# Mid-layer accumulators packed into one PSUM bank, and the small operand of VectorE's long products moved to the freed bank

### What is the reference?

```python
h = conv1x1(h, q1_w, q1_b)              # 32 channels -> 4 ("mid"), for all pixels
h = jax.nn.relu(h)
h = jnp.squeeze(conv1x1(h, q2_w, q2_b)) # 4 -> 1: the image of tokens
...
scores, idx = jax.lax.top_k(sim, 16)    # two halves, 8 heads, 64 keys each
index = (idx[0][..., :, None] + idx[1][..., None, :] * 64).reshape(..., 256)
score = (scores[0][..., :, None] + scores[1][..., None, :]).reshape(..., 256)
final_scores, pk_idx = jax.lax.top_k(score, 16)
final_indices = jnp.take_along_axis(index, pk_idx, axis=-1)
final_scores = jax.nn.softmax(final_scores, axis=-1)
ind = final_indices + offsets           # one row of 2 x 64 per token, head and k
k = jnp.einsum('bnhk,bnhkd->bnhd', final_scores, keys_table[ind])
v = jnp.einsum('bnhk,bnhkd->bnhd', final_scores, values_table[ind])
```

### What does the change do?

The mid layer's weights become 48 columns wide (16 zeros, the 16 weights, 16 zeros), and pixel chunks 0 to 3 and 4 to 7 take different 32-column windows of them, so that chunk c+4 lands in the 16 rows that chunk c leaves zero. All sums stay in bank 0, with the same eight matmuls of 512 columns a layer; the copy behind them is 512 wide in place of 1024, and the matmuls behind that are four in place of eight. Bank 1 is free and holds 512 words a partition for VectorE: the index steps, the places and the high indices of the ranking (128 words each), and up to three pieces' weights of 16 words, copied there shortly before they are used. The four 128x2048 products and compares of each ranking now read one operand from PSUM, and so do the products of pieces 2, 8, 9, 10 and 13 in the steady groups (2, 6 and 10 in group 1's pass; the tail's pieces as before). Some 128x128 steps of the ranking read and write PSUM as well. `q2c` is loaded by eight small DMAs in place of one. Lines that only carry the new width or drop the second bank's declarations are cut.

```diff
...
+QW = 3 * GB * MID
...
-    q2m = np.kron(np.eye(4), np.vstack([np.kron(np.eye(GB), np.ones((MID, 1))), one((16, GB))]))
+    q2m = np.kron(np.eye(8), np.kron(np.eye(GB), np.ones((MID, 1))))
...
-        w2_now, w1_now, q_now = sb("w2_now", C), sb("w1_now", P), sb("q_now", C)
-        q_all = sb("q_all", (L + 1) * C)
+        w2_now, w1_now, q_now = sb("w2_now", C), sb("w1_now", P), sb("q_now", QW)
+        q_all = sb("q_all", (L + 1) * QW)
...
-        q1_s, q2_s, q2b_s, q2blk = sb("q1_s", MID), sb("q2_s", 1), sb("q2b_s", 1), sb("q2blk", 16)
+        q1_s, q2_s, q2b_s, q2blk = sb("q1_s", MID), sb("q2_s", 1), sb("q2b_s", 1), sb("q2blk", C)
...
+        weights_seq = sem("weights_seq")
...
-        N_EARLY, N_LOADS = 6, 11
+        N_EARLY, N_LOADS = 13, 11
...
+        STEPS, PLACE, HIGH, WEIGHTS = 0, HE * K, 2 * HE * K, 3 * HE * K
+
+        def dve_words(at, dims, rows=(0, P)):
+
+            return strided(ps, BANK + at, dims, rows)
...
             loads = [(cst[:, :], const), (w2_all[:, :], w2s), (b2_all[0:2 * C, :], b2), (w2q_s[0:C + 1, 0:(2 * L + 1) * P], w2q),
-                     (q1_s[0:C + 1, :], q1t), (q2_s[:, :], q2c), (b1_all[0:1, :], b1), (q2b_s[:, :], q2b),
+                     (q1_s[0:C + 1, :], q1t)] + \
+                    [(q2_s[r:r + 16, :], q2c[r // 32 * 32:r // 32 * 32 + 16, :]) for r in range(0, P, 16)] + \
+                    [(b1_all[0:1, :], b1), (q2b_s[:, :], q2b),
...
                 for c in range(8):
-                    q = c % 4
-                    ins = mm(ps[32 * q:32 * q + 32, c // 4, :], weights, pix[:, c * BANK:(c + 1) * BANK],
+                    q, o = c % 4, 16 * (1 - c // 4)
+                    ins = mm(ps[32 * q:32 * q + 32, 0, :], weights[:, o:o + C], pix[:, c * BANK:(c + 1) * BANK],
...
-                mid_layer(q_now[:, :], False).then_inc(q_full, 1)
+                mid_layer(q_now, False).then_inc(q_full, 1)
...
-                for c in range(8):
-                    q = c % 4
-                    mm(ps[32 * q:32 * q + 32, c // 4, 0:16], zero[:, 0:C], zero[:, 0:16], start=True, stop=False,
+                for q in range(4):
+                    mm(ps[32 * q:32 * q + 32, 0, 0:16], zero[:, 0:C], zero[:, 0:16], start=True, stop=False,
...
-                mid_layer(q_all[:, L * C:(L + 1) * C], True).then_inc(pe_step, 1)
+                mid_layer(q_all[:, L * QW:(L + 1) * QW], True).then_inc(pe_step, 1)
...
-                for i in range(8):
-                    ins = mm(ps[:, 6, i * 16:(i + 1) * 16], mid[:, i * P:(i + 1) * P], q2blk[:, :])
+                for i in range(4):
+                    ins = mm(ps[:, 6, i * C:(i + 1) * C], mid[:, i * P:(i + 1) * P], q2blk[:, :])
...
-                copy(q_now[:, :], q_all[:, l * C:(l + 1) * C]).then_inc(staged, 1)
+                copy(q_now[:, :], q_all[:, l * QW:(l + 1) * QW]).then_inc(staged, 1)
...
-                copy(mid[:, :], ps[:, 0:2, :].rearrange("p a b -> p (a b)"), ACT.Relu).then_inc(act_step, 1)
+                copy(mid[:, 0:BANK], bank(0), ACT.Relu).then_inc(act_step, 1)
...
-            def piece(k, turn, last=False):
+            def weights_near(ks, seq):
+
+                seq.add(v.tensor_copy(dve_words(WEIGHTS, [(1, len(ks) * K)]), wts[:, ks[0] * K:(ks[-1] + 1) * K]))
+                seq.so_far(dve)
+                return {k: dve_words(WEIGHTS + i * K, [(1, K), (0, P)]) for i, k in enumerate(ks)}
+
+            def piece(k, turn, last=False, weights=None):
                 slot = k % RING
+                if weights is None:
+                    weights = strided(wts, k * K, [(1, K), (0, P)])
...
                     rows = strided(ring, slot * K * P, [(P, K), (1, P)])
-                    v.tensor_tensor(rows, rows, strided(wts, k * K, [(1, K), (0, P)]), ALU.mult).then_inc(piece_seq, 1)
+                    v.tensor_tensor(rows, rows, weights, ALU.mult).then_inc(piece_seq, 1)
...
-                steps, posf, code, whole, base, behind, place, found, row = [
+                code, whole, base, behind, found, row = [
...
-                    for i in (0, 1, 2, 3, 0, 2, 1, 3, 2)]
+                    for i in (1, 2, 0, 1, 2, 1)]
+                place = dve_words(PLACE + mine.start, [(1, n * K)])
...
-                lo, hi = HE * K + mine.start, 3 * HE * K + mine.start
+                lo = HE * K + mine.start
...
-                seq.add(v.tensor_scalar(vi[:, hi:hi + n * K], iu[:, HE * K + mine.start:HE * K + mine.stop], float(NK), None, ALU.mult))
+                seq.add(v.tensor_scalar(dve_words(HIGH + mine.start, [(1, n * K)]), iu[:, HE * K + mine.start:HE * K + mine.stop],
+                                        float(NK), None, ALU.mult))
...
-                at = HE * NC + mine.start
-                v.tensor_tensor(strided(sims2, at + 1, by_head), strided(vi, lo + 1, by_head), strided(vi, lo, by_head), ALU.subtract)
-                seq.add(v.tensor_copy(strided(sims2, at, [(K, n)]), strided(vi, lo, [(K, n)])))
+                v.tensor_tensor(dve_words(STEPS + mine.start + 1, by_head), strided(vi, lo + 1, by_head), strided(vi, lo, by_head),
+                                ALU.subtract)
+                seq.add(v.tensor_copy(dve_words(STEPS + mine.start, [(K, n)]), strided(vi, lo, [(K, n)])))
...
                     ins.then_inc(top_ready, 1)
-                seq.add(v.tensor_copy(posf, pos[:, mine]))
+                seq.add(v.tensor_copy(place, pos[:, mine]))
...
                 hot3 = strided(oneh, 0, [(K * K, n), (K, K), (1, K)])
-                place_of = strided(sims2, HE * NC + HE * K + mine.start, [(1, n * K), (0, K)])
+                place_of = dve_words(PLACE + mine.start, [(1, n * K), (0, K)])
...
                 seq.so_far(dve)
-                seq.add(v.tensor_tensor(hot3, hot3, strided(sims2, at, [(K, n), (0, K), (1, K)]), ALU.mult))
+                seq.add(v.tensor_tensor(hot3, hot3, dve_words(STEPS + mine.start, [(K, n), (0, K), (1, K)]), ALU.mult))
...
                 seq.add(v.tensor_scalar(whole, code, 1.0 / CODE, ROUND - 0.5, ALU.mult, ALU.add))
-                seq.add(v.tensor_tensor(posf, posf, code, ALU.subtract))
+                seq.add(v.tensor_tensor(place, place, code, ALU.subtract))
...
                 seq.so_far(dve)
-                seq.add(v.tensor_tensor(place, posf, behind, ALU.add))
+                seq.add(v.tensor_tensor(place, place, behind, ALU.add))
...
                 seq.so_far(dve)
-                seq.add(v.tensor_tensor(hot3, hot3, strided(vi, hi, [(K, n), (0, K), (1, K)]), ALU.mult))
+                seq.add(v.tensor_tensor(hot3, hot3, dve_words(HIGH + mine.start, [(K, n), (0, K), (1, K)]), ALU.mult))
...
+                wseq = Steps(weights_seq, 3, 0 if g_last is None else g_last + 1)
...
-                def pieces(turn, ks):
+                def pieces(turn, ks, near=()):
                     if turn is not None:
+                        weights = weights_near(near, wseq) if near else {}
...
                                 dve.wait_ge(kv_saved, g_last + 1)
-                            piece(k, turn)
+                            piece(k, turn, weights=weights.get(k))
...
                             (lambda: (ranks(0, 7), ranks(1, 2)), lambda: pieces(g_rank, [0, 1])),
-                            (lambda: (pieces(g_rank, [2]), ranks(1, 4)), lambda: (pieces(g_rank, [3, 4]), ranks(1, 1))),
-                            (lambda: ranks(1, 3), lambda: (ranks(1, 2), pieces(g_rank, [5, 6])))]
+                            (lambda: (pieces(g_rank, [2], [2]), ranks(1, 4)), lambda: (pieces(g_rank, [3, 4]), ranks(1, 1))),
+                            (lambda: ranks(1, 3), lambda: (ranks(1, 2), pieces(g_rank, [5, 6], [6])))]
...
                     plan = [(lambda: ranks(0, 5), lambda: (ranks(0, 1), pieces(g_last, [11, 12]))),
-                            (lambda: (ranks(0, 4), pieces(g_last, [13])), lambda: (ranks(0, 1), pieces(g_last, [14, 15]))),
+                            (lambda: (ranks(0, 4), pieces(g_last, [13], [13])), lambda: (ranks(0, 1), pieces(g_last, [14, 15]))),
                             (lambda: ranks(1, 5), lambda: (ranks(1, 1), pieces(g_rank, [0, 1]))),
-                            (lambda: (ranks(1, 4), pieces(g_rank, [2])), lambda: (ranks(1, 1), pieces(g_rank, [3, 4])))]
+                            (lambda: (ranks(1, 4), pieces(g_rank, [2], [2])), lambda: (ranks(1, 1), pieces(g_rank, [3, 4])))]
...
-                                              strided(ps, 6 * BANK + ci * S, [(16, 4), (4, 4), (1, GB)], r),
+                                              strided(ps, 6 * BANK + ci * GB, [(C, 4), (2 * GB, 4), (1, GB)], r),
...
-                pieces(g_rank, later[3])
+                pieces(g_rank, later[3], later[3])
+                if g_rank is not None:
+                    wseq.close()
...
-                ins = v.tensor_tensor(strided(q_all, s * C, [(MID, GB), (1, MID)]), strided(ps, 2 * BANK + s * MID, [(0, GB), (1, MID)]),
```

(3 more changed lines are left out.)

### What did one profiled run look like?

The page is one execution under the profiler, slowest core; times in us unless marked ns, Lnnn a source line. Parts: engine busy times, 40 slices in busy tenths (PEclk is TensorE's granted clock), DMA queues, the critical chain, the costliest instruction groups (busy, mean ns, idle before and its releaser), DMA issues.

```text
span 2986.2 us, 57872 instructions
## 1 busy us (share of the span) xinstructions
PE 1767.8 (59%) x22582; PEld 1363.4 (46%) x22582; DVE 1707.0 (57%) x4651; ACT 1215.2 (41%) x2729; POOL 2081.0 (70%) x2052
## 2 busy tenths in 40 slices
PE   7888777677726775567736875567736863002102
PEld 6656655455625554455525644455535643002001
DVE  1237747665666755665656755765666845673322
ACT  4443644455424553444424553444524642122110
POOL 0004777777777777777777777777777777777775
PEclk9998998888768877788768977788768975555555
DMA  2101321322122312322122222232122211111111
GB/s 100 63 33 61 114 82 50 113 83 83 50 85 80 112 52 52 105 91 82 50 84 81 89 74 53 81 116 80 52 84 79 80 52 51 48 50 52 51 51 37
DMA packets 75497, 215.50 MB, mean 72 GB/s; under 512 B 36313, under 2 KB 37722, under 8 KB 71232
## 3 DMA queue, kind: packets, MB, share of 16 engines
q0 software_dynamic: 65536, 134.35, 16.7%
q1 hardware_dynamic: 7616, 78.58, 7.0%
q10 hardware_dynamic: 2176, 0.52, 0.1%
HBM read 212.80 MB, written 0.52 MB: 71 GB/s over the span
## 4 chain that ended last, share of the span: by engine, by line
POOL 68%; issue 21%; PE 6%; DVE 3%; ACT 1%; POOLq 0%; DMA 0%; SPq 0%; DVEq 0%
POOL ring L1404 68%; PE ps L361 5%; PE ps L364 1%; DVE modes L987 1%; DVE kv L968 0%; DMA ring<-in_table,idx 0%; DVE iu L1119 0%; DVE sims L1107 0%; DVE iu L1111 0%; DVE ring L966 0%; ACT pixT L727 0%; ACT vk L727 0%; POOLq L138 0%; DVE oneh L1182 0%; DVE oneh L1200 0%
## 5 line engine op out<-in xcount | busy, mean ns | idle before, releaser
L1404 POOL DMA_INDIRECT ring<-in_table,idx x2048 | 2080.8, 1016 | 881.3 <-issue 623.5
L968 DVE TENSOR_REDUCE kv<-ring 128x128 f32<-128x2048 f32 x128 | 464.7, 3635 | 390.8 <-ACT ring L820 386.0
L820 ACT ACTIVATE ring<-ring,wts 128x128 f32<-128x128 f32 x1264 | 376.8, 392 | 680.4 <-DMA ring<-in_table,idx 675.8
L361 PE MATMUL ps<-w_now,mixed 128*48 128x128 f32 x768 | 145.1, 375 | 324.9 <-ACT mixed L727 324.9
L361 PEld LDWEIGHTS ps<-w_now,mixed 128*48 128x48 f32 x768 | 130.7, 178 | 333.1 <-ACT mixed L727 328.1
L361 PEld LDWEIGHTS ps<-cst,pixT 128*128 128x128 f32 x2048 | 248.5, 202 | 13.8 <-issue 13.1
L966 DVE TENSOR_TENSOR ring<-ring,wts 128x2048 f32<-128x2048 f32 x49 | 112.2, 2289 | 245.2 <-DMA ring<-in_table,idx 245.2
L361 PE MATMUL ps<-cst,pixT 128*128 128x96 f32 x2048 | 249.4, 285 | 1.6 <-issue 1.5
L361 PE MATMUL ps<-modes,fw_now 128*32 128x16 f32 x9216 | 126.0, 191 | 209.3 <-DVE modes L987 188.1
L987 DVE TENSOR_TENSOR modes<-modes,ps 64x576 f32<-64x576 f32 x128 | 148.8, 1163 | 171.3 <-PE ps L361 169.2
L361 PE MATMUL ps<-zxT,cst 128*128 128x512 f32 x512 | 228.3, 599 | 22.0 <-ACT zxT L727 22.0
(11 more groups left out here) (182 smaller groups left out, 2808.3 us busy)
## 6 DMA issues: line engine op xcount, KB each, us to landing
fw_now<-in_fw SPq DMA_DIRECT2D x32, 2304.0 KB
ring<-in_table,idx POOLq DMA_INDIRECT x2048
cst<-in_const SPq DMA_DIRECT2D x1, 560.5 KB, 4.1
img_in<-in_x SPq DMA_DIRECT2D x8, 64.0 KB, 9.5
pk_s<-in_pk SPq DMA_DIRECT2D x1, 512.0 KB
out_h<-res ACTq DMA_DIRECT2D x8, 64.0 KB, 2.5
wq_s<-in_wq SPq DMA_DIRECT2D x2, 130.0 KB
w_all<-in_w1s SPq DMA_DIRECT2D x1, 256.0 KB
```

The lines of the kernel that those rows point to most:

```text
L361: return nc.tensor.matmul(out_, lhsT, rhs, start=start, stop=stop, **kw)
L820: ins = nc.scalar.activation(rows, rows, ACT.Copy, scale=wts[:, k * K + m:k * K + m + 1])
L968: v.tensor_reduce(kv[:, k * P:(k + 1) * P], strided(ring, slot * K * P, [(1, P), (P, K)]), AX.X, ALU.add).then_inc(slots, 1)
L1404: pool.indirect_dma_start(out=ring[:, o:o + P], out_offset=None, in_=table, in_offset=bass.IndirectOffsetOnAxis(ap=idx[:, k * K + m:k * K ...
```

### How long did it take before?

| | us |
|---|---|
| median of three runs (lowest, highest) | 2992.3 (2990.63, 2996.03) |
| span of the profiled execution | 2986.2 |
| GpSimd busy | 2081.0 |
| GpSimd idle ahead of a gather: "issue" | 623.5 |
| GpSimd idle ahead of a gather: released by VectorE's indices (L1209) | 257.5 |
| GpSimd idle ahead of a gather: released by VectorE's sums (L968) | 0.3 |
| VectorE busy | 1707.0 |
| VectorE idle ahead of the sums of pieces (L968) | 390.8 |
| VectorE idle ahead of its products of pieces (L966) | 245.2 |
| TensorE matmul busy | 1767.8 |

### Did it help?

The kernel now needs 4.0% less time.

The changed kernel takes 2876.99 us (median of four runs, 2875.73 to 2878.71) against 2994.16 us for the kernel before (2990.63 to 2997.72) timed beside it (four runs as well). The ratio is 0.9604, with a 95% interval of 0.959 to 0.9618: about 117 us less. Forecast were 2881 us, between 2866 and 2902.

The account below looks back on a forecast made before the run. GpSimd's stream of 2048 gathers was taken as the bound. Rankings (67.5 us) and products of pieces (43 us), together 111 us less, gave a forecast of 2881 us, range 2866 to 2902.

Parts of the forecast that it names:

- What sets the end: GpSimd's stream of 2048 gathers sets the end and goes on doing so; VectorE idles some 636 us ahead of pieces.
- The cause: VectorE's long products with all operands in SBUF lengthen gathers, some 156 us in all; with one operand from PSUM, none.
- The ranking's term: Four long products of each ranking read one operand from PSUM: 15 full rankings of 4.5 us give 67.5 us.
- The pieces' term: Products of pieces: 33 of 49 change, at about 1.3 us each by duration, giving 43 us.
- The small terms: Weight copies, half-wide mid copy, four fewer matmuls: off the path or a few us; loads may delay the first gather as little.
- The other side: Stall depends on broadcast operand or length, not place; gathers stay long, 2996 us; chance within 0.2% 0.03, slower 0.02.

### Why was the prediction right?

**What sets the end.** The prediction took the stream of 2048 gathers on GpSimd as the bound and said that every microsecond taken from it would be taken from the time, as the other engines had slack. It did set it before and after: the stream from the first gather to the last shortened from 2704.6 to 2592.3 us, and the profiled span fell from 2986.2 to 2875.6. VectorE's idle time ahead of the sums of pieces paid for it, with 281.0 us left of 390.8. GpSimd's waits for a free ring slot did not grow into a cost, and the 0.30 us between two gathers stayed (622.9 us in all, before 623.5).

**The cause.** The main cause of the 117 us is that a VectorE product with both operands in SBUF stops a GpSimd gather until the product ends, and that the same product with one operand in PSUM does not. It was shown twice. With only the place of the small operands put back into SBUF, and the packed bank, the narrower copy and the other edits kept, the kernel took 3007.6 us, above the kernel before (2995.4). With all operands left in SBUF but each long product cut into four instructions, it took 2899.1 us: the gather slips through at the end of each. In the traces of the kernels before and after, each gather lengthened by a long product of the ranking or of a piece ends 0.81 to 0.83 us after the product, which is a stop until its end and no sharing of a rate.

The Trainium skill has a rule that fits this. Its page "SBUF — State Buffer", section "Who interferes with whom", states that a VectorE instruction with two SBUF inputs contends with a GpSimd instruction that reads SBUF, and that one with at most one SBUF input outside the two-port modes does not. By that rule the gain was to be had wherever one operand moves to PSUM, and the traces agree: 68.2 us of stops in the ranking became 0. The same section tells of a probe in which `tensor_copy` stalled a DMA issued by GpSimd and `tensor_tensor` did not. For the indirect gathers of this kernel, which read their row numbers from SBUF, the measurement differs: 1.42 us of stop a product.

**The ranking's term.** Forecast were 15 rankings at 4.5 us, 67.5 us, read from one ranking in the timeline. The trace has 68.2 us of stops in them, the change brought them to 0, and with the ranking's operands alone in PSUM the kernel was 65.6 us faster than before. One sample was safe for three of a ranking's four products: they stopped a gather for 1.01 to 1.09 us in each of the 15 rankings. For the first product it was luck. Its stops ran from 0.95 to 2.11 us, with a mean of 1.36, and the ranking that was read happened to have 1.32.

**The pieces' term.** Forecast were 33 products at 1.3 us, 43 us. The stops under products of pieces fell from 68.1 to 22.7 us, by 45.4 us. That the two are near is luck in part, since two errors of the forecast offset each other. The forecast put 156 us into lengthened gathers, by taking a free one at 0.94 us, and had 88 us left beside the rankings. Counted one by one above 0.943 us the stops are 148.3 us, which leaves 80. The 1.3 us then came from dividing by the products' durations, and that division was off for each kind: a stop under a product of a piece was 1.42 us, and one of the attention's 30 products stopped gathers for 0.36 us (10.7 us in all, where the division leaves 24). Divided by duration, the 80 us would have given 1.23 us a product and 41 us in all. A product of 1.23 us is shorter than the 1.25 us from one gather to the next, so a gather may miss it or meet only its end. The ranking's products are as long as those of pieces (2.29 us) and stopped a gather for 1.14 us in the mean. Stops do not go by duration.

**The small terms.** The first gather came 1.1 us later and the tail grew by 0.6. The additional loads can account for the first: VectorE's first work on loaded biases started at 8.79 us in place of 6.54. The matmuls and the copy that became fewer or narrower brought nothing that shows, as forecast for work beside the path: with them kept and only the operands back in SBUF, the kernel was no faster than before.

**The other side.** The way in which the time could have stayed, that the stop hangs on length or on the broadcast and not on where the operand lies, is ruled out. The products kept their length (2.29 us) and their broadcast and stopped nothing once `ps` was among their inputs; put back into SBUF, they stopped gathers again. Nor is it enough to be long and to read SBUF: VectorE's 158 sums over 128x2048 elements, which read one operand, lengthened no gather in the kernel before.

**The size.** The timed runs differ by 117 us, 6 us more than the 111 us forecast, and the profiled spans by 110.6. The profiled execution of the kernel before was some 6 us faster than the median of its timed runs. What differed in those is not traced. The start can differ by that much: in two traces with the same loads the first gather started 6.7 us apart, with a granted TensorE clock of 0.96 and 0.99 of full speed up to it.

### What carries over to other kernels?

Where GpSimd issues indirect DMAs all the time, look at the gathers that take longer than the rest and at what VectorE does as they end; if long elementwise products of two SBUF operands stand there (here fp32, 128x1024 and 128x2048), VectorE is stopping GpSimd, however idle VectorE is. Put one operand, the small broadcast one, into PSUM. Where no PSUM is free, cutting the product into shorter instructions gave 96 us of the 117 at a cost of 0.5 to 0.6 us of VectorE for each product, which was free here because VectorE waited for the gathers anyway. Estimate the gain from the sum of the lengthened gathers by cause, not from the durations of the products.

### What did the runs show of the hardware that was not expected?

- What a stopped gather still has to do when the product ends is 0.82 us of its 0.94. A gather that is already running when the product starts is nearly always left alone, even where the product starts right behind it: in the kernel before, 30 gathers started 0.02 to 0.11 us ahead of a 128x2048 product of two SBUF operands, and none was lengthened (the one at 1579.73 us is an example). In the four traces where these products are not cut, 72 of 74 such gathers went free. The two others were stopped nearly in full, one of them in the kernel after: it started at 465.22 us, the product at 465.31, and it took 3.19 us. What decides between the two is not shown.
- VectorE's products are not lengthened by the gathers: the 49 products of pieces before took 2.27 to 2.33 us.
- The length of a stop is a matter of phase. Within a ranking it is set by the product before: the gather that this one let go ends 0.82 us after it, the next has run 0.12 us after 0.30 us more, and so 1.24 us after the first product's end, when the second still has 1.08 us of its 2.29 to run. The stops under second products are 1.07 to 1.09 us in all 15 rankings. Products that start as the piece's last gather lands stopped gathers for 0.94 to 1.05 us throughout the kernel before; others for 1.42 or some 1.68 us in one group after the other, and one kind for 1.89 to 2.43. The repetition is not certain: with the weights' copy ahead of the product, the stops of the same two pieces of a group were 1.75 us in every steady group of one kernel (all operands in SBUF), but 1.43, 1.55 or 2.10 us in another (the ranking's operands in PSUM).
- So two variants with the same work on the path can differ by 10 us: with the operands put back into SBUF, the long products stopped gathers for 14.4 us more than in the kernel before, and the kernel took 3007.6 us in place of 2995.4.
